# Which engine multiplies the table factors, and in which order: VectorE and GpSimd exchange the low sines and the coarse products

### What does this kernel compute?

```python
dt = jnp.exp(log_dt)                            # (256,)
w = -jnp.exp(log_w_real) + 1j * w_imag          # (256, 64)
dtA = w * dt[:, None]
K = dtA[:, :, None] * jnp.arange(512)
Cm = Cc * (jnp.exp(dtA) - 1.0) / w              # Cc: the complex input, 32 images
h = 2 * jnp.einsum('chn,hnl->chl', Cm, jnp.exp(K)).real
h = h + attention(layernorm(h))
h = h + experts(layernorm(h))
```

### What does the change do?

VectorE's high products move ahead of the low fractions, and the two coarse products come to VectorE behind them, also ahead of the low fractions. The low sines go from the end of VectorE's work to GpSimd, behind its low cosines. No operation is added or left out.

```diff
@@ -153,9 +153,9 @@
             for n, some in enumerate(LO_HALVES):
                 pool.wait_ge(lo_cos_ready, n + 1)
                 G.tensor_tensor(by_power("lo_cos")[:, some, :], T["cosine"][:, some, :], T["size"][:, some, :], ALU.mult)
-            co = slice(CO0, ALL)
-            G.tensor_tensor(T["coarse_a"], T["cosine"][:, co, :], T["size"][:, co, :], ALU.mult)
-            G.tensor_tensor(T["coarse_b"][:], T["frac"][:, co, :], T["size"][:, co, :], ALU.mult)
+            for n, some in enumerate(LO_HALVES):
+                pool.wait_ge(lo_sin_ready, n + 1)
+                G.tensor_tensor(by_power("lo_sin")[:, some, :], T["frac"][:, some, :], T["size"][:, some, :], ALU.mult)
 
         @block.vector
         def _(dve):
@@ -248,16 +248,19 @@
             step(V.scalar_tensor_tensor(out=xb[hi, 0, :], in0=gr[hi, :], scalar=-2.0, in1=d[hi, :], op0=ALU.mult, op1=ALU.mult))
 
 
-            for n, some in enumerate(LO_HALVES):
-                dve.wait_ge(lo_whole, n + 1)
-                fractions(some, lo_turns)
-
-
             twos = slice(HI0, CO0)
             dve.wait_ge(hi_cos_ready, 1)
             step(V.tensor_tensor(T["turn_cos"], T["cosine"][:, twos, :], T["size"][:, twos, :], ALU.mult))
             dve.wait_ge(hi_sin_ready, 1)
             step(V.tensor_tensor(T["turn_sin"], T["frac"][:, twos, :], T["size"][:, twos, :], ALU.mult))
+            co = slice(CO0, ALL)
+            V.tensor_tensor(T["coarse_a"], T["cosine"][:, co, :], T["size"][:, co, :], ALU.mult)
+            V.tensor_tensor(T["coarse_b"][:], T["frac"][:, co, :], T["size"][:, co, :], ALU.mult)
+            for n, some in enumerate(LO_HALVES):
+                dve.wait_ge(lo_whole, n + 1)
+                fractions(some, lo_turns)
+
+
 
 
             for j in range(DOUBLINGS):
@@ -277,9 +280,6 @@
             V.sem_inc(first_half, 1)
 
 
-            for n, some in enumerate(LO_HALVES):
-                dve.wait_ge(lo_sin_ready, n + 1)
-                V.tensor_tensor(by_power("lo_sin")[:, some, :], T["frac"][:, some, :], T["size"][:, some, :], ALU.mult)
 
         @block.scalar
         def _(act):
```

### What does the profiler show before the change?

One profiled execution on the slowest core, in us unless ns is written; L12 is line 12 of the kernel. 1 busy time (PEld: TensorE's weight loads), 2 busy tenths in 40 slices (PEclk: granted clock), 3 DMA queues, 4 the chain that ended last, 5 costly groups with the idle time before them and its releaser, 6 DMA issues.

```text
span 1013.1 us, 21178 instructions
## 1 busy us (share of the span) xinstructions
PE 894.1 (88%) x5376; PEld 521.0 (51%) x5376; DVE 847.8 (84%) x2222; ACT 653.4 (64%) x1141; POOL 393.6 (39%) x617
## 2 busy tenths in 40 slices
PE   0019999917999999999999999999999999999996
PEld 0019999903455555555555555555555555555542
DVE  7998999805888888888888888888888888888884
ACT  5716666624676767776676777776766777666652
POOL 1336666563333333333333333333333333333420
PEclk9999999957999999999999999999999999999998
DMA  1002222192344444333333444444444333333433
GB/s 37 0 13 61 66 66 65 41 132 55 83 112 111 114 115 109 104 104 104 104 104 104 114 114 112 119 121 114 114 114 114 104 104 104 104 104 104 108 100 104
DMA packets 237168, 95.52 MB, mean 94 GB/s; under 512 B 215393, under 2 KB 224993, under 8 KB 237153
## 3 DMA queue, kind: packets, MB, share of 16 engines
q1 hardware_dynamic: 227664, 92.20, 34.3%
q0 software_dynamic: 9488, 3.15, 2.9%
HBM read 15.09 MB, written 16.78 MB: 31 GB/s over the span
## 4 chain that ended last, share of the span: by engine, by line
PE 74%; POOL 2%; DVE 2%; issue 1%; ACT 1%; DMA 1%; POOLq 0%; DVEq 0%; SPq 0%; ACTq 0%
PE bank L827 21%; PE bank L838 11%; PE bank L64 8%; PE bank L756 6%; PE bank L801 6%; PE bank L757 5%; PE bank L802 5%; PE bank L758 5%; PE bank L803 5%; PE bank L813 1%; POOL up L686 1%; DVE hidden L1043 0%; DVE p_lo L1010 0%; DMA hidden_t<-hidden 0%; DMA yt<-y 0%
## 5 line engine op out<-in xcount | busy, mean ns | idle before, releaser
L827 PE MATMUL bank<-up,yt 128*128 128x512 bf16 x1024 | 236.7, 379 | 2.3 <-DMA yt<-y 1.5
L518 PE MATMUL mix<-p,q 128*128 128x128 f32 x512 | 103.1, 283 | 78.5 <-DVE q L475 78.5
L699 POOL TENSOR_SCALAR scale<-moments 128x1 f32<-128x1 f32 x128 | 28.3, 221 | 335.3 <-DVE moments L984 335.0
L827 PEld LDWEIGHTS bank<-up,yt 128*128 128x128 f16 x1024 | 100.0, 98 | 109.5 <-DMA yt<-y 1.9
L1043 DVE SCALAR_TENSOR_TENSOR hidden<-bank,gates,silu 128x128 bf16<-128x128 f32 x512 | 143.6, 343 | 9.6 <-ACT silu L893 9.5
L888 ACT ACTIVATE p_hi<-bank 128x512 f16<-128x512 f32 x128 | 69.6, 595 | 111.3 <-PE bank L64 111.3
L997 DVE TENSOR_REDUCE neg_max<-bank 128x1 f32<-128x512 f32 x128 | 88.2, 689 | 60.9 <-PE bank L758 60.9
L838 PE MATMUL bank<-down,hidden_t 128*128 128x512 bf16 x512 | 121.9, 381 | 3.6 <-DMA hidden_t<-hidden 2.0
L518 PEld LDWEIGHTS mix<-p,q 128*128 128x128 f32 x512 | 78.7, 194 | 83.8 <-issue 83.8
L756 PE MATMUL bank<-x_hi 128*128 128x512 f16 x256 | 98.4, 384 | 23.5 <-POOL x_lo L713 21.5
L905 ACT ACTIVATE x_hi<-bank,shift,scale 128x512 f16<-128x512 f32 x64 | 49.5, 773 | 83.8 <-POOL shift L704 83.8
(11 more groups left out here) (147 smaller groups left out, 1761.8 us busy)
## 6 DMA issues: line engine op xcount, KB each, us to landing
out<-h_t SPq DMA_DIRECT2D x64, 256.0 KB, 2.1
h<-h_t SPq DMA_DIRECT2D x31, 512.0 KB, 3.2
c<-in_c SPq DMA_DIRECT2D x128, 64.0 KB, 2.2
up<-in_w POOLq DMA_DIRECT2D x16, 128.0 KB, 4.4
down<-in_w POOLq DMA_DIRECT2D x1, 1024.0 KB, 11.0
yt<-y SPq DMA_TRANSPOSE x64, 2.7
hidden_t<-hidden SPq DMA_TRANSPOSE x64, 2.7
xt_lo<-x_lo SPq DMA_TRANSPOSE x32, 2.8
```

Source lines behind the costliest of these rows:

```text
L518: last = nc.tensor.matmul(PS[2 * p + s][:, h * P:(h + 1) * P], W[term][s][:, h, :, :].rearrange("p a1 a0 -> p (a1 a0)"), W["p"][p][:, :, s ...
L827: last = mm(F[2 * half + w][:], W["yt"][:, c, 0, k, :], W["up"][:, k, half, w, :], start=(k == 0), stop=(k == LC - 1))
```

### How long did it take before?

| | before |
|---|---|
| time, median of 3 | 1017.12 us (1017.06 to 1017.67) |
| the profiled execution's own time | 1015.29 us |
| span of the profile | 1013.1 us |
| busy: PE, VectorE (DVE), ScalarE (ACT), GpSimd (POOL) | 88%, 84%, 64%, 39% |
| first matmul of the mixing stage starts at | 72.37 us |

### What was expected?

The table stage was taken to end with its last engine, GpSimd after the change, 3.3 to 4.0 us earlier, with everything after it untouched: 1017.1 - 3.9 = 1013.2 us, range 1012.0 to 1015.4.

### Faster or slower?

Run time went down by 0.56%.

The changed kernel takes 1011.36 us (median of 5 runs, 1010.73 to 1013.42), the kernel before in the same comparison 1017.12 us (1016.81 to 1017.67): ratio 0.9944, 95% interval 0.993 to 0.9959, that is 5.8 us faster (4.2 to 7.1). The profiled execution took 1010.73 us with a span of 1008.6 us, against 1015.29 and 1013.1 before.

What follows compares the result with a forecast made beforehand.

Steps and rivals of the forecast that it cites:

- The stage and its end: Table stage, before the first matmul: ends with its last engine, 3.3 to 4.0 us earlier, and the gain arrives in full.
- VectorE's chain: Table stage: four products take 3.8 us together, fractions end at 45.5 us, doublings at 60.2, 1.7 us earlier than before.
- GpSimd's products: Table stage: second low-cosine product from 50.6 to 55.5 us, low sines 9.2 us to 64.7 (or 65.5), making GpSimd last.
- The way to the slower side: Table stage: VectorE's last doubling and ScalarE's copies wait until after 64.7 us, stage ends at 74, kernel about 1022; slower 0.05.

### Why was the prediction right in its mechanism and too small in its size?

The main cause of the 5.8 us: before, VectorE's high sine (768 elements, both inputs in SBUF) ran into GpSimd's first low-cosine product and took 4.67 us instead of 0.96, on the chain that ended the table stage. The change puts it ahead of GpSimd's work. That this wait is the main part is shown by a run that moves no operation at all: with GpSimd's first product held until VectorE's high products were done, and as many GpSimd instructions as before, the kernel took 1012.9 us against 1016.17 for the kernel before (ratio 0.997, interval 0.9957 to 0.9982), and the next stage started at 65.56 us instead of 69.04. In the changed kernel it starts at 64.02; the further 1.5 us come from the low sines, which ran for 6.64 us at VectorE's end and now run on GpSimd while VectorE doubles.

- The stage and its end. Forecast: the table stage ends when its last engine ends, and a gain there arrives in full. Nearly right: the stage after it starts 5.02 us earlier and the span is 4.5 us shorter. It isn't a rule: when one wait more held GpSimd's first product back, the next stage started 3.5 us earlier and 1.75 us arrived, because GpSimd, with one instruction more, then began the last stage's weight loads 2.2 us late.
- VectorE's chain. Forecast: four products at 0.95 us, the fractions to 45.5 us, the doublings to 60.2. Measured: 0.96, 0.96, 0.96 and 0.95 us, 45.53 and 60.26 us.
- GpSimd's products: the step that failed. Forecast: its products take what they took before, 4.90 us for 2048 elements and 4.3 to 5.1 for 1792, so that it ends at 64.7 us (at 65.5 by the upper figure). It ended at 63.71. The lengths of before held waits of GpSimd itself: undisturbed, its products take 4.58 and 4.20 us and the two low sines 8.54 instead of the forecast 9.2. The wait goes both ways, and I had seen it on VectorE's row alone. With the exchange made but the old order kept, GpSimd's cosines took 5.06 and 4.87 us again, and its sines 9.96. The term was mis-sized by 1.0 us; with it right the forecast would have been 1012.2 us. That is 1.0 of the 1.8 us by which the forecast missed. The measured 1011.36 lies below the range given, 1012.0 to 1015.4, and the term alone would not have taken it there.
- The rest. From 5.02 us at the stage to 5.8 in the medians, 0.7 us is not explained by the traces: the two profiled executions differ by 4.56 us (1015.29 and 1010.73). The kernel before took 1017.12 us in this comparison and 1016.37 and 1016.17 in two later ones, and the interval of the result (4.2 to 7.1 us) holds all these figures. The time that an execution takes beyond its span varied from 2.1 to 4.0 us among 20 executions of the kernel before. So scatter is large enough for the 0.7 us; that it is the cause is not shown.
- The way to the slower side. Feared: the doublings wait behind GpSimd's longer run. They didn't: with operands in PSUM they took 0.43, 0.70 and 1.22 us beside GpSimd as before. The fear holds for products with both inputs in SBUF: with the exchange alone, three of them waited for 11.7 us together and the kernel took 1022.12 us (ratio 1.006). So the exchange of work pays only with the new order.

The Trainium skill, page "SBUF — State Buffer", section "Who interferes with whom", says that a VectorE instruction with two SBUF inputs contends with a GpSimd instruction that reads SBUF, and that one with at most one SBUF input does not outside the two-port modes; its section "SBUF: two separate sides" adds that the later of the two is blocked altogether. The traces agree: 4.65 to 5.20 us against 0.96 for products with both inputs in SBUF, and no lengthening of the doublings, which have an operand in PSUM. They differ in one place, if "later" is read from the starts of rows: in the kernel before, VectorE's high cosine started 0.23 us behind GpSimd's first product and was not held up (0.95 us).

### What carries over to other kernels?

Where two engines can block each other, a row's length in a busy stretch is not the operation's own time: take it from a stretch in which the other engine is idle, on both engines, before a sum is built on it. Look for a product that takes several times what its neighbour of the same shape takes, and ask what the other engine ended just before it did; moving it ahead, or holding the other engine back by a wait, can be worth more than moving work between engines. After an edit of one stage, compare the start of every later stage as well: an instruction more on one engine can take back in a later stage what the edit won.

### What did the runs show of the hardware that was not expected?

The start of a GpSimd row is not the moment from which it blocks VectorE. In the kernel before, its first low-cosine product starts at 41.34 us, yet VectorE's high cosine, which starts at 41.57, takes its usual 0.95 us, and it is GpSimd's row that is longer, by 0.87 us (5.07 against 4.20). The high sine, which starts at 42.56, then waits for GpSimd. VectorE's fractions, which read SBUF twice too, were still running when GpSimd's row started (to 41.65 us); that GpSimd waited for them and that the high cosine then went in ahead of it would fit, but no row shows it.

One instruction more on GpSimd, a memset split in two while it idles, delays its first weight load of the third stage, some 135 us after the table stage: it is idle for 8.58 us before that load instead of 6.15. The same delay appeared with one wait more (8.36) and with two more products (8.29); the five traces with the old number of GpSimd instructions show 6.15 or 6.16. In the traces it took 2.2 us from the wait's gain, and it went when the wait was made without an instruction more (3.3 us faster than the kernel before instead of 1.75).

No row of GpSimd shows what it does in this time, but the DMA queues show something. In the three traces with a late load, one packet of 8 KB moves inside the idle time on a queue of the kind "instruction", and it begins 1.7 us before the load; with the memset split, at 200.95 us before the load at 202.66. In the window from 199.7 to 202.6 us that trace has:

```profile
q14 instruction: 1, 0.01, 0.7%
```

In the other five traces no packet moves in the idle time, and the next one on this queue begins 1.0 to 1.3 us after the load has started. So the late load goes with a fetch of instructions in front of it. That these are GpSimd's instructions, and that it waits for them, is not shown, since the queue names no engine. The Trainium skill, page "Runtime: NRT & Kernel Launch", section "Instruction fetch mechanics", says that instructions come in blocks, and that a jump to a block that is not there stalls the engine until it has been fetched; the packet and the dependence on the program's length fit that.
